# Layer 2's attention on TensorE and VectorE: value products in three pieces among the maxima, and all masks of the maxima added by VectorE

### Which function is being tuned?

```python
def _L2_attn_ref(x, w_qkv, w_o):
    ...
    keys = jnp.repeat(xk, N_REP, axis=1)
    values = jnp.repeat(xv, N_REP, axis=1)
    scale = 1.0 / jnp.sqrt(jnp.float32(HEAD_DIM))
    scores = jnp.einsum('bhsd,bhtd->bhst', xq, keys) * scale
    causal = jnp.tril(jnp.ones((seq, seq), dtype=bool))[None, None]
    scores = jnp.where(causal, scores, -jnp.inf)
    probs = jax.nn.softmax(scores, axis=-1)
    out = jnp.einsum('bhst,bhtd->bhsd', probs, values)
    out = out.transpose(0, 2, 1, 3).reshape(bs, seq, N_HEADS * HEAD_DIM)
    return out @ w_o
```

### What does the change do?

In layer 2 alone (`select`), every unit of maxima is masked by VectorE, one pass for each head of the unit (four passes of 256 columns and four of 128 in place of three reductions of 512), and TensorE's three mask products a turn are left out. TensorE's turn is ordered anew: the value products, one block of sixteen matmuls before, come in three pieces (key tile 0 after score unit 1, tile 1 after maxima unit 3, tiles 2 and 3 after unit 5), the turning of the next group's maxima comes after score unit 2 instead of after maxima unit 0, and the units of maxima stand elsewhere among the scores. ScalarE copies the turned maxima and then the value sums behind its third exponential; before, the first came behind the second and the other behind the fourth. VectorE takes all eleven units of maxima before it normalises the group's output; before, the last came behind that. The order of layer 3 is not changed.

```diff
-    MASKED_BY_DVE = (2, 3)
+    MASKED_BY_DVE = tuple(range(NT)) if select else (2, 3)
...
-        MS = sb("MS", [P, len(MASKED_BY_DVE) * GH, S])
+        MS = sb("MS", [P, 2 * GH, S])
...
-                    if u == 1 and more(n, 1):
+                    if u == (2 if select else 1) and more(n, 1):
                         maxima((i + 1) % NBUF, n + 1)
-                    if u == 3 and from_group(n, 1):
+                    if u == (2 if select else 3) and from_group(n, 1):
                         out_rows(n)
...
                     if t in MASKED_BY_DVE:
-                        N, h = (t + 1) * P, heads[0]
-                        dve.tensor_tensor_reduce(MS[:, u, 0:N], maxima_of(i * TOPS, u)[:, 0], MASK[:, S - N:S], 1.0, -BIG,
-                                                 ALU.add, ALU.max, MX[:, t, h:h + 1]).then_inc(top_ready, 1)
+                        N = (t + 1) * P
+                        for e, h in enumerate(heads):
+                            ins = dve.tensor_tensor_reduce(MS[:, u % (2 * GH), e * N:(e + 1) * N],
+                                                           maxima_of(i * TOPS, u)[:, e], MASK[:, S - N:S], 1.0, -BIG,
+                                                           ALU.add, ALU.max, MX[:, t, h:h + 1])
+                        ins.then_inc(top_ready, 1)
...
-                    maxima(i + 2, n + 2, range(TOPS - 1))
+                    maxima(i + 2, n + 2, range(TOPS if select else TOPS - 1))
                 if from_group(n, 1):
                     normalise(i - 1, n, 2 * r + (i - 1) // 2)
                 if more(n, 2):
-                    maxima(i + 2, n + 2, range(TOPS - 1, TOPS))
+                    maxima(i + 2, n + 2, range(TOPS if select else TOPS - 1, TOPS))
                     split(n + 2)
...
-                                        start=(e == 0), stop=not masked)
+                                        start=(e == 0), stop=not masked and e == len(heads) - 1)
...
+                def values_of(tiles):
+                    for j in tiles:
+                        if j == 0:
+                            pe.wait_ge(v_loaded[(i - 1) % 2], 16 * (2 * r + (i - 1) // 2 + 1))
+                        ins = values(i - 1, n, j)
+                    if j == NT - 1:
+                        ins.then_inc(pv_done, 1)
+
...
+                if select:
+                    beside((0,))
+                    score_unit(i, n, 1)
+                    if behind:
+                        values_of((0,))
+                    beside((1,))
+                    score_unit(i, n, 2)
+                    if more(n, 1):
+                        turn_maxima(n + 1)
+                    beside((2,))
+                    score_unit(i, n, 3)
+                    beside((3,))
+                    if behind:
+                        values_of((1,))
+                    beside((4, 5))
+                    if behind:
+                        values_of((2, 3))
+                    beside((6, 7))
+                    score_unit(i, n, 4)
+                    beside((8,))
+                    if behind:
+                        turn_out(n)
+                    beside((9,))
+                    score_unit(i, n, 5)
+                    beside((10,))
+                    return
```

### Where does the old version spend its time?

How to read it: one execution, slowest core, us unless ns; L and a number is a source line. 1 busy time by engine, 2 the same in 40 slices (tenths; PEclk the granted TensorE clock), 3 DMA queues, 4 the chain that set the end, 5 groups by cost and what they waited for, 6 DMA issues and landing times. The chain is left out here.

```text
span 2239.0 us, 30284 instructions
## 1 busy us (share of the span) xinstructions
PE 2062.7 (92%) x9701; PEld 1200.8 (54%) x9702; DVE 1165.9 (52%) x3020; ACT 719.3 (32%) x1202; POOL 415.8 (19%) x610
## 2 busy tenths in 40 slices
PE   7999999899879599999889799995999799999899
PEld 3444444455545366666544344443666577777644
DVE  1446355788646477777401255423333676676323
ACT  1111111345412156556500022210323355555410
POOL 1000000123325122222311122202443000000050
PEclk8999999999989699999999899997999799999999
DMA  7030110121138657777553246469544377777482
GB/s 288 0 117 0 57 57 0 57 89 57 57 115 185 148 97 127 120 128 124 143 196 130 81 131 206 124 216 285 157 142 140 73 125 126 131 128 126 134 277 89
DMA packets 144868, 278.89 MB, mean 125 GB/s; under 512 B 56973, under 2 KB 67350, under 8 KB 131895
## 3 DMA queue, kind: packets, MB, share of 16 engines
q1 hardware_dynamic: 132966, 243.65, 42.7%
q0 software_dynamic: 6560, 21.50, 3.7%
q10 hardware_dynamic: 5248, 12.59, 1.6%
HBM read 188.22 MB, written 85.26 MB: 122 GB/s over the span
## 5 line engine op out<-in xcount | busy, mean ns | idle before, releaser
L2015 ACT ACTIVATE g_PT<-g_pS 128x1024 f32<-128x1024 f32 (+1 forms) x192 | 166.0, 881 | 130.7 <-PE g_pS L2147 128.6
L2015 ACT ACTIVATE d_PT<-d_pS 128x1024 f32<-128x1024 f32 (+1 forms) x192 | 163.6, 881 | 126.2 <-PE d_pS L2144 125.9
L2066 DVE CUSTOM_DVE_ANT_0 g_MS<-g_pX,g_MASK 128x512 f32<-128x512 f32 (+1 forms) x256 | 152.4, 623 | 92.1 <-PE g_pX L2128 86.9
L2066 DVE CUSTOM_DVE_ANT_0 d_MS<-d_pX,d_MASK 128x512 f32<-128x512 f32 (+1 forms) x256 | 152.7, 623 | 74.3 <-PE d_pX L2128 69.8
L1810 PE MATMUL f_pA<-f_W,f_XT 128*128 128x512 f32 x384 | 175.8, 600 | 12.0 <-DMA f_RBIAS<-in_rbias 12.0
L2128 PE MATMUL d_pX<-d_KS,d_QS 96*128 96x256 f32 (+3 forms) x512 | 160.3, 378 | 24.6 <-DVEq L2058 16.4
L2128 PE MATMUL g_pX<-g_KS,g_QS 96*128 96x256 f32 (+3 forms) x512 | 162.1, 382 | 12.4 <-DVEq L2058 10.1
L2144 PE MATMUL g_pS<-g_QS,g_KS 104*128 104x256 f32 (+3 forms) x512 | 134.4, 341 | 2.8 <-DMA g_QS<-g_MR 2.4
L2038 POOL TENSOR_SCALAR_AFFINE_SELECT d_PT<-d_PT 128x512 f32<-128x512 f32 x128 | 81.5, 637 | 282.3 <-ACT d_PT L2015 282.2
L2128 PEld LDWEIGHTS d_pX<-d_KS,d_QS 96*128 96x128 f32 x512 | 85.3, 197 | 69.4 <-DVE d_MX L2066 29.7
L496 PE MATMUL a_pO<-a_MW,a_SG 128*128 128x512 f32 x256 | 119.8, 604 | 0.0
(11 more groups left out here) (391 smaller groups left out, 3567.8 us busy)
## 6 DMA issues: line engine op xcount, KB each, us to landing
d_QS<-c_q SPq DMA_DIRECT2D x64, 256.0 KB, 4.5
d_KS<-c_k SPq DMA_DIRECT2D x128, 128.0 KB, 5.7
g_QS<-f_q SPq DMA_DIRECT2D x64, 256.0 KB, 4.3
g_KS<-f_k SPq DMA_DIRECT2D x128, 128.0 KB, 5.6
m_W<-in_w SPq DMA_DIRECT2D x12, 1024.0 KB, 18.8
j_ys<-j_Y SPq DMA_DIRECT2D x48, 256.0 KB, 3.3
f_v<-f_V SPq DMA_DIRECT2D x4, 1088.0 KB, 4.6
g_V<-f_v SPq DMA_DIRECT2D x32, 136.0 KB, 2.9
```

The source lines that it names most:

```text
L2015: act.activation(PT[i % 2][:, heads[0]:heads[-1] + 1, OFF[j]:OFF[j] + N], scores_of(u), ACT.Exp, scale=SCALE).then_inc(exp_ready, 1)
L2066: dve.tensor_tensor_reduce(MS[:, u, 0:N], maxima_of(i * TOPS, u)[:, 0], MASK[:, S - N:S], 1.0, -BIG, ALU.add, ALU.max, MX[:, t, h:h + 1]). ...
```

### How long did it take before?

| | before |
|---|---|
| time, median of 3 runs | 2238.01 us (2237.86 to 2240.62) |
| profiled execution: its own time, its span | 2240.66 us, 2239.0 us |
| busy: PE (TensorE), DVE (VectorE), ACT (ScalarE), POOL (GpSimd) | 92%, 52%, 32%, 19% of the span |
| layer 2's maxima, PE `d_pX` L2128, first and last start | 765.2 to 1095.1 us |
| DVE's masked maxima of layer 2, L2066: busy, idle before them | 152.7 us, 74.3 us (69.8 us of it ended by PE's `d_pX`) |
| mean granted TensorE clock | 0.953 of full speed |

### What was expected?

It took hand-overs through two buffers between nearly full TensorE (8.2 us) and VectorE (8.5 us) to hold a turn at about 9.4 us; 1.0 us less over some 31 turns gave 2207 us, between 2192 and 2230.

### Did it help?

The kernel now needs 0.81% less time.

The changed kernel takes 2217.69 us (median, 2214.71 to 2220.23) against 2237.94 us for the kernel before in the same comparison: 0.9919 of its time, 95% interval 0.9901 to 0.9937, so 20 us less. The profiled execution took 2220.23 us with a span of 2218.5 us. The granted clock is 0.953 of full speed in both.

The account below looks back on a forecast made before the run.

Parts of the forecast that it names:

- the loss before: Layer 2's old turn of 10.41 us: 1.7 us were stretched matmuls and waits, TensorE and VectorE being late in turn.
- the mask products at about 0.45 us a turn: TensorE in layer 2's turn: removing three mask products with their weight loads saves about 0.45 us.
- both engines' floors: Least time per changed layer 2 turn: TensorE's remaining work 8.2 us, VectorE's about 8.5 us; neither expected to be reached.
- the pace of the value products in one block: TensorE: 5,120 columns in 2.35 us, applied to the turn's 15,360 columns and 1,024 of mask, giving about 7.5 us.
- the 1.20 us they were put at: TensorE's eight transposes a turn, priced from 0.60 us for four in the timeline.
- the prices of one pass: VectorE's masked maxima: 0.42 us for 256 columns, 0.29 us for 128; 2.84 us in place of 2.05 a turn.
- every turn at 9.4 us: Layer 2's attention after the change: a turn of about 9.4 us, 1.0 us less than before.
- its strongest way to the other side: Maxima sent about 1 us later beside key loads delay next first scores, say 0.3 us a turn: 2248 us; slower 0.13.
- 31 turns: Layer 2's attention stage of 32 turns: 1.0 us saved in each of some 31 steady turns, 31 us in all.

### Why was the prediction right, and where its steps missed?

The kernel became faster by 20 us, to 2217.7 us. The forecast was 2207 us, 31 us faster, within 2192 to 2230.

**Main cause.** The new order of TensorE's turn took away the time that it lost to waiting for VectorE, and the masks moved to VectorE then made its turn shorter. Before, VectorE stood idle for 2.09 us a turn while TensorE ran all value products in one block, and elsewhere in the turn TensorE waited for what VectorE had not yet read or split (4.8 and 2.8 us shown in 250 us). With the new order alone, masks as before, a turn fell from 10.35 to 9.87 us, TensorE was marked busy throughout, and the kernel took 0.9958 (0.9942 to 0.9973) of its time. Taking the three mask products away then gave another 0.46 us, down to 9.40 us in an undisturbed turn. With the masks moved alone, in the old order, a turn rose to 10.81 us and the kernel took 1.0058 (1.0041 to 1.0075) of its time, as TensorE waited 20.7 us in 23 turns for the split maxima. The two parts are not a sum of two gains: one is a loss without the other. What stays open is how much of the order's 0.48 us comes from the values in three pieces and how much from the later turning of the maxima, since no run moved one without the other; the wait for the split maxima when the masks are moved alone suggests that the later turning matters.

**Right in kind, too large in size: the loss before.** The prediction said that the two engines took turns at being late, and put 1.7 us of the old turn down to stretched matmuls and waits. The new order alone, with all of TensorE's matmuls kept, saves 0.48 us a turn and leaves TensorE marked busy throughout. In the turn of 10.41 us that was shown, 0.4 us was already marked as idle. So most of the 1.7 us was TensorE's own work, and its busy figure of 96% was closer to the truth than the estimate that set it aside.

**Right: the mask products at about 0.45 us a turn.** The difference between the new order with them and the short turns without them is 0.46 us.

**Missed: both engines' floors.** It gave TensorE a floor of 8.2 us and VectorE one of 8.5 us, and expected neither to be reached. TensorE's is reached, but it lies at 9.4 us. In a turn of 9.40 us TensorE is marked busy throughout, which alone settles little, as the ends of matmuls are modelled. But with plain reductions in place of VectorE's passes for each head, no mask at all on those tiles, the shortest turn stayed at 9.38 us; with the maxima sent 0.6 us earlier it stayed at 9.39 us; and with the mask products kept the turn was longer by 0.46 us. The floor was worked out from the pace of the value products in one block, 5,120 columns in 2.35 us, which is too good for the other matmuls. The starts in a short turn show it (TensorE's matmuls alone; start us, us):

```profile
902.75 1.05 PE L2173 MATMUL d_pV<-d_PT,d_V 128*17 128x512 f32 x8
903.73 0.50 PE L2131 MATMUL d_pX<-d_KS,d_QS 96*128 96x512 f32 x1
...
904.43 0.60 PE L2159 MATMUL d_pM<-d_ident,d_MN 128*8 128x128 f32 x4
904.78 0.47 PE L2131 MATMUL d_pX<-d_KS,d_QS 96*128 96x512 f32 x1
...
905.78 0.84 PE L2173 MATMUL d_pV<-d_PT,d_V 128*17 128x384 f32 x8
906.55 0.62 PE L2131 MATMUL d_pX<-d_KS,d_QS 96*128 96x384 f32 x2
907.10 0.84 PE L2173 MATMUL d_pV<-d_PT,d_V 128*17 128x256 f32 x16
907.87 0.70 PE L2131 MATMUL d_pX<-d_KS,d_QS 96*128 96x384 f32 x2
...
909.32 0.60 PE L2184 MATMUL d_pM<-d_ident,d_OV 128*128 128x128 f32 x4
909.67 0.48 PE L2131 MATMUL d_pX<-d_KS,d_QS 96*128 96x256 f32 x2
```

From each piece to what follows it, the values take 2.52 us and the eight transposes 0.70 us, less than the 1.20 us they were put at. That leaves 6.18 us of the 9.40 for the 10,240 columns of scores and maxima, where the pace of the values gives 4.70. Why these matmuls are slower no run here separates. VectorE's floor was put too high, since eight busy times were added up: it went from 7.63 to 8.05 us, while the prices of one pass, 421 and 288 ns, were right. That the turn of 9.4 us came out is then partly luck: no sum gave it, and it was set between the old turn and two floors that were both wrong.

**Missed: every turn at 9.4 us.** The mean is 9.56 us. The prediction named the cause as its strongest way to the other side, but put it out of the likely case: the next group's maxima go out one exponential later in the turn, while the turn itself is shorter, and their DMA has only 4.91 us before the first scores need it, where it had 6.4 us before. In long turns TensorE waits for it (0.59 us of shown wait in a turn of 10.22 us). With a quarter of the key bytes loaded beside it nearly all turns took 9.4 us, mean 9.43. The 28 turns took 267.8 us, and at 9.40 us each they would take 263.2: these are 4.6 us of the 11 us that are missing from the forecast.

On queues that share the DMA engines, the Trainium skill, page "DMA: Bandwidth & Descriptors", section "Queues, rings and completion order", says that each engine goes round the queues that have work, a packet at a time, and that the completion increment lands only after every earlier write of that engine, across its queues. The trace agrees as far as it can: with all key bytes on SyncE's queue up to 5.68 us passed from the issue of the small DMA on ScalarE's queue to the first scores, with a quarter of them 5.03 us at most. How the engine chose among them no run here shows.

**Missed: 31 turns.** The gain reaches 28. In the last two turns there are no more maxima to make ahead, and the end of the stage hangs on the weights of what follows, which are loaded only from the last turns on and which GpSimd multiplies before it makes the last keys' triangle. GpSimd's wait for these weights, and TensorE's wait for GpSimd behind it, after the change (us in total, times, longest):

```profile
PE d_pV L2173 <- POOL d_PT L2038: 8.3, 1, 8.3
...
POOL e_W L2310 <- DMA e_WO<-in_wo: 7.4, 1, 7.4
```

The same wait for the weights was 5.5 us before. From the 29th copy of the value sums to the last it takes 28.3 us before and 29.2 us after the change, so turns that end sooner seem only to wait longer here. Three turns at 1.0 us that gained nothing, and 0.9 us given back, are 3.9 us more. Together with 4.6 us of long turns that is 8.5 us. Of the other 2 to 3 us, 1.4 us is arithmetic on the shortest turn: from 10.35 to 9.40 us it is 0.95 us, not 1.0, in 28 turns; the rest is within the spread of the runs.

### What carries over to other kernels?

When two engines hand buffers to each other in both directions, a long block of work on one that needs nothing from the other is worth cutting up and laying between the hand-overs, and what the other makes is worth fetching later (here the two were tried only together); and moving work from one to the other pays only once the order has made the giver the limit, so try the two apart before adding their gains. After shortening a turn, look for what has a fixed latency within it (here a DMA with 4.9 us to land beside a DMA share of 0.81), and for a tail that hangs on something that the turns do not speed up.

### What did the runs show of the hardware that was not expected?

Passes of VectorE that follow each other without a wait start closer together than each lasts. In the timeline after the change (start us, us):

```profile
900.11 0.42 DVE L2067 CUSTOM_DVE_ANT_0 d_MS<-d_pX,d_MASK 128x256 f32<-128x256 f32 x1
...
900.46 0.42 DVE L2067 CUSTOM_DVE_ANT_0 d_MS<-d_pX,d_MASK 128x256 f32<-128x256 f32 x1
...
901.51 0.28 DVE L2067 CUSTOM_DVE_ANT_0 d_MS<-d_pX,d_MASK 128x128 f32<-128x128 f32 x1
...
901.73 0.28 DVE L2067 CUSTOM_DVE_ANT_0 d_MS<-d_pX,d_MASK 128x128 f32<-128x128 f32 x1
```

One of 256 columns lasts 0.42 us and the next starts after 0.35; one of 128 lasts 0.28 us and the next starts after 0.22. So eight passes cost about 2.3 us and not the 2.84 us that their durations add up to, and four passes of 128 columns take about 0.9 us where one reduction took 0.68 us. That VectorE's busy time grew by only 0.42 us a turn fits this.
